# x of two chunks, and h of one, picked by one-hot matmuls in a recommendation tower

### Which function is being tuned?

```python
# e: [512, 39, 16], one row from each of 39 tables
z0 = einsum('bid,bjd->bdij', e, e).reshape(512, 16, 39 * 39)
cur0 = relu(einsum('bdk,kl->bld', z0, W0))        # W0: [1521, 128]
next_h, direct0 = split(cur0, 2, axis=1)          # 64 and 64
z1 = einsum('bid,bjd->bdij', e, next_h).reshape(512, 16, 39 * 64)
cur1 = relu(einsum('bdk,kl->bld', z1, W1))        # W1: [2496, 128]
z = concatenate([direct0, cur1], 1).sum(-1)       # [512, 192]
h = concatenate([z, dense_ctx], 1)
y = relu(relu(h @ W_top1 + b_top1) @ W_top2 + b_top2) @ W_top3
```

### What was edited?

Chunks 0 and 1 are gathered with eleven indirect DMAs each (three groups of 39 partitions, 11, 11 and 10 samples) and are no longer stored and loaded back. TensorE multiplies the gathered rows with one-hot matrices that VectorE builds by comparison, three matmuls for each position, and ScalarE copies the results to `x`; chunk 0's `h` is spread in the same way, by four matmuls and four copies. `e` has three buffers in place of two, and the gathers are issued in another order: chunks 0 to 3 and four gathers of chunk 4 stand ahead of the first load of a pair. Before its first pick TensorE multiplies zeros, 15 times.

```diff
@@ constants
 PARTS = 3
 GATHERS = 10
+PICKED = 2
+PICK_GATHERS = 11
...
-AHEAD = 6
+AHEAD = 4
+ES = 3
+WARM_UP = 15
@@ tower: buffers
-        e = sb("e", [P, 2, GATHERS * D])
-        x_rows = [nc.dram_tensor(f"x_rows{c}", [FR, NC], F32, kind="Internal").ap() for c in range(2)]
+        x_row_sb = sb("x_row_sb", [P, POS, P])
+        h_row_sb = sb("h_row_sb", [P, HB, P])
+        key_sb = sb("key_sb", [P, PARTS + 1])
+        pick_x = sb("pick_x", [P, PARTS, POS, P])
+        pick_h = sb("pick_h", [P, HB, P])
+        zeros = sb("zeros", [P, NC])
+        e = sb("e", [P, ES, PICK_GATHERS * D])
+        warm_ps = acc1[0]
+        h0_ps = h1_ps
+        x_ps = [h1_ps + [acc1[1]], [acc1[1], acc0[1]] + h1_ps[:3]]
@@ sync
+            sp.dma_start(x_row_sb[:, :, :], x_row.broadcast_to([P, POS, P])).then_inc(picks_in, 16)
+            sp.dma_start(key_sb[:, :], row_key).then_inc(picks_in, 16)
+            sp.dma_start(h_row_sb[:, :, :], h_row.broadcast_to([P, HB, P])).then_inc(picks_in, 16)
             sp.dma_start(w1_sb[:, :, :], w1).then_inc(w1_in, 16)
-            for c in range(CH):
+            for c in range(PICKED, CH):
...
@@ gpsimd
-            def load_x(c):
-                pool.wait_ge(x_stored[c], X_STORED)
-                for a in range(POS):
-                    pool.indirect_dma_start(
-                        out=x_at(c)[:, a, :], out_offset=None, in_=x_rows[c][0:F, :],
...
+            gather(1, 0, PICK_GATHERS)
+            gather(2, 0, GATHERS)
+            gather(3, 0, GATHERS)
+            gather(4, 0, AHEAD)
             pool.wait_ge(index_in, 16)
-            gather(1, 0, AHEAD)
-            for c in range(CH):
...
+            for m in range(1, CH // 2):
+                load_pair(m)
+                for c in (2 * m + 2, 2 * m + 3):
+                    if c < CH:
+                        gather(c, AHEAD if c % 2 == 0 else 0, GATHERS)
+                if 2 * m + 4 < CH:
+                    gather(2 * m + 4, 0, AHEAD)
@@ tensor
+            def pick(c):
+                pe.wait_ge(gathered[c], gathered_of(c))
+                for a in range(POS):
+                    if c == 1 and a >= 2:
+                        pe.wait_ge(h0_ready, a - 1)
+                    for r in range(PARTS):
+                        first = r * PICK_GATHERS * D
+                        width = min(PICK_GATHERS * D, NC - first)
+                        ins = nc.tensor.matmul(x_ps[c][a][:, first:first + width], pick_x[:, r, a, :],
+                                               e[:, c, 0:width], start=True, stop=True)
+                    ins.then_inc(x_mm[c], 1)
+
+            pe.wait_ge(zeroed, 1)
+            for n in range(WARM_UP):
+                nc.tensor.matmul(warm_ps[:, :], zeros[:, 0:P], zeros[:, :], start=True, stop=True)
+            pe.wait_ge(picks_ready, PARTS + 1)
+            pick(0)
             pe.wait_ge(w0_ready, 1)
             for k in range(U0):
                 contract0(0, k)
+            pe.wait_ge(x_ready[0], POS)
+            pe.wait_ge(h_ready, 1)
+            for b in range(HB):
+                nc.tensor.matmul(h0_ps[b][:, :], pick_h[:, b, :], h_direct[:, 0, :],
+                                 start=True, stop=True).then_inc(h0_mm, 1)
+            pick(1)
             pe.wait_ge(w1_in, 16)
...
@@ scalar
 (take_h)
+                if c == 0:
+                    for b in range(HB):
+                        act.wait_ge(h0_mm, b + 1)
+                        nc.scalar.activation(h[:, 0, b, :], h0_ps[b][:, :], ACT.Copy).then_inc(h0_ready, 1)
+                    return
...
+            def take_x(c):
+                for a in range(POS):
+                    act.wait_ge(x_mm[c], a + 1)
+                    nc.scalar.activation(x_at(c)[:, a, :], x_ps[c][a][:, :], ACT.Copy).then_inc(x_ready[c], 1)
+
+            take_x(0)
             take_h(0)
+            take_x(1)
@@ vector
+            nc.vector.memset(zeros[:, :], 0.0).then_inc(zeroed, 1)
...
+            dve.wait_ge(picks_in, 48)
+            for n in range(PARTS):
+                nc.vector.tensor_scalar(pick_x[:, n, :, :], x_row_sb[:, :, :], key_sb[:, n:n + 1], None,
+                                        ALU.is_equal).then_inc(picks_ready, 1)
+            nc.vector.tensor_scalar(pick_h[:, :, :], h_row_sb[:, :, :], key_sb[:, PARTS:], None,
+                                    ALU.is_equal).then_inc(picks_ready, 1)
```

More of the change, by code:

```diff
@@ L26 @@
 GATHERS = 10
+PICKED = 2
+PICK_GATHERS = 11
+IDS = PICKED * PICK_GATHERS + (CH - PICKED) * GATHERS
 TAIL_P = PARTS * F
@@ L70, with tower @@
 H1_AT, H2_AT, Y_AT, H1_DIRECT_AT = 4, 6, 8, 9
-def tower(nc, ids, table_starts, x_index, dense_t, table, w0a, w0b, w1, wt1, b1, wt2, b2, wt3, out):
+def tower(nc, ids, table_starts, x_index, x_row, h_row, row_key, dense_t, table, w0a, w0b, w1, wt1, b1, wt2, b2, wt3, out):
     with ExitStack() as ctx:
@@ L82, in sem @@
             return ctx.enter_context(nc.semaphore(name))
-        ids_sb = sb("ids_sb", [P, CH * GATHERS], I32)
-        starts_sb = sb("starts_sb", [P, CH * GATHERS], I32)
-        rows_sb = sb("rows_sb", [P, CH * GATHERS], I32)
+        ids_sb = sb("ids_sb", [P, IDS], I32)
+        starts_sb = sb("starts_sb", [P, IDS], I32)
+        rows_sb = sb("rows_sb", [P, IDS], I32)
         index_sb = sb("index_sb", [P, POS], I32)
+        x_row_sb = sb("x_row_sb", [P, POS, P])
[4 more added lines that the diff above has]
+        zeros = sb("zeros", [P, NC])
         w0_ij = sb("w0_ij", [P, TILES0, L])
@@ L126, in tower @@
         rows_ready = sem("rows_ready")
+        picks_in = sem("picks_in")
+        picks_ready = sem("picks_ready")
+        x_mm = [sem(f"x_mm{c}") for c in range(PICKED)]
+        x_ready = [sem(f"x_ready{c}") for c in range(PICKED)]
+        h0_mm = sem("h0_mm")
+        h0_ready = sem("h0_ready")
         zeroed = sem("zeroed")
-        gathered = [sem(f"gathered{s}") for s in range(2)]
-        x_stored = [sem(f"x_stored{s}") for s in range(2)]
+        gathered = [sem(f"gathered{s}") for s in range(ES)]
+        x_stored = [sem(f"x_stored{s}") for s in range(ES)]
         x_in = [[sem(f"x_in{s}_{a}") for a in range(POS)] for s in range(XS)]
-        x1_in = [sem(f"x1_in{a}") for a in range(POS)]
         h_in = [[sem(f"h_in{s}_{q}") for q in range(HB // 2)] for s in range(2)]
@@ L160, in x_at, with ids_at, gathered_of, stored_of @@
             return x[:, m % XS, :, first:first + NC]
-        GATHERED = 16 * GATHERS
+        def ids_at(c):
+            return c * PICK_GATHERS if c < PICKED else PICKED + c * GATHERS
+        def gathered_of(c):
+            return 16 * (GATHERS * (c // ES + 1) + (1 if c % ES < PICKED else 0))
+        def stored_of(c):
+            return X_STORED * (c // ES + (0 if c % ES < PICKED else 1))
+        def loaded_of(m):
+            return 16 * (m // XS + m % XS)
+        def spread_of(c):
+            return H_IN * (c // 2 + c % 2)
         X_STORED = 16 * (PARTS + 2)
@@ L170, in _ @@
             sp.dma_start(index_sb[:, :], x_index).then_inc(index_in, 16)
+            sp.dma_start(x_row_sb[:, :, :], x_row.broadcast_to([P, POS, P])).then_inc(picks_in, 16)
+            sp.dma_start(key_sb[:, :], row_key).then_inc(picks_in, 16)
+            sp.dma_start(h_row_sb[:, :, :], h_row.broadcast_to([P, HB, P])).then_inc(picks_in, 16)
             sp.dma_start(w1_sb[:, :, :], w1).then_inc(w1_in, 16)
-            for c in range(CH):
-                sp.wait_ge(gathered[c % 2], GATHERED * (c // 2 + 1))
-                rows = x_rows[c] if c < 2 else x_pair[c // 2][:, c % 2 * NC:(c % 2 + 1) * NC]
+            for c in range(PICKED, CH):
+                sp.wait_ge(gathered[c % ES], gathered_of(c))
+                rows = x_pair[c // 2][:, c % 2 * NC:(c % 2 + 1) * NC]
                 for r in range(PARTS):
@@ L177, in _ @@
                     sp.dma_start(rows[0:F, first:first + GATHERS * D],
-                                 e[r * F:(r + 1) * F, c % 2, :]).then_inc(x_stored[c % 2], 16)
+                                 e[r * F:(r + 1) * F, c % ES, 0:GATHERS * D]).then_inc(x_stored[c % ES], 16)
                 for n in range(2):
@@ L183, in _ @@
                         rows[:, first:first + D].rearrange("(j k) d -> j k d", k=TAIL_F),
-                        e[TAIL_P:TAIL_END, c % 2, at:at + TAIL_F * D].rearrange("j (k d) -> j k d", d=D),
-                    ).then_inc(x_stored[c % 2], 16)
+                        e[TAIL_P:TAIL_END, c % ES, at:at + TAIL_F * D].rearrange("j (k d) -> j k d", d=D),
+                    ).then_inc(x_stored[c % ES], 16)
             sp.wait_ge(y_ready, len(COLS))
@@ L192, in gather @@
             def gather(c, first, end):
-                if c >= 2 and first == 0:
-                    pool.wait_ge(x_stored[c % 2], X_STORED * (c // 2))
+                if c >= ES and first == 0:
+                    if c - ES < PICKED:
+                        pool.wait_ge(x_mm[c - ES], POS)
+                    else:
+                        pool.wait_ge(x_stored[c % ES], stored_of(c - ES))
```

(73 more changed lines are left out.)

### Where does the old version spend its time?

How to read it: one execution, slowest core, us unless ns; L and a number is a source line. 1 busy time by engine, 2 the same in 40 slices (tenths; PEclk the granted TensorE clock), 3 DMA queues, 4 the chain that set the end, 5 groups by cost and what they waited for, 6 DMA issues and landing times.

```text
span 453.2 us, 2757 instructions
## 1 busy us (share of the span) xinstructions
PE 398.2 (88%) x936; PEld 177.6 (39%) x936; DVE 295.5 (65%) x275; ACT 26.6 (6%) x47; POOL 259.6 (57%) x211
## 2 busy tenths in 40 slices
PE   0015799099999999999999999999999999999997
PEld 0002344044444444444444444444444444444445
DVE  1021684087759778787787878787887877788300
ACT  1000000000000000000000000000000000000212
POOL 5777778788878888878885888588505000000000
PEclk9998699679999999999999999999999999999998
DMA  8143632615291565066505750575147403131000
GB/s 281 35 119 47 177 57 60 208 39 104 58 256 30 107 221 117 5 119 220 105 12 99 231 103 14 93 235 85 32 84 238 80 16 69 24 57 37 0 0 0
DMA packets 26400, 43.92 MB, mean 97 GB/s; under 512 B 7265, under 2 KB 12465, under 8 KB 26258
## 3 DMA queue, kind: packets, MB, share of 16 engines
q10 hardware_dynamic: 10896, 18.77, 21.4%
q0 software_dynamic: 10960, 22.30, 17.5%
q1 hardware_dynamic: 4530, 2.68, 2.0%
HBM read 25.66 MB, written 1.28 MB: 59 GB/s over the span
## 4 chain that ended last, share of the span: by engine, by line
PE 79%; POOL 14%; issue 4%; DMA 2%; DVE 0%; ACT 0%; DVEq 0%
PE acc L261 56%; PE acc L249 19%; POOL e L197 11%; POOL x L205 2%; PE acc L282 2%; PE h_ps L272 2%; DMA x<-x_pair,index_sb 1%; DMA starts_sb<-table_starts 1%; PE acc L291 0%; POOL x L216 0%; DVE prod L405 0%; POOL rows_sb L223 0%; DVE zin_b L435 0%; ACT cur L360 0%; ACT h_sb L371 0%
## 5 line engine op out<-in xcount | busy, mean ns | idle before, releaser
L261 PE MATMUL acc<-prod,w_sb 128*128 128x512 f32 x640 | 280.0, 596 | 8.3 <-DVE prod L422 8.3
L422 DVE TENSOR_TENSOR prod<-x,h 128x1024 f32<-128x1024 f32 x160 | 194.3, 1224 | 68.7 <-PE acc L261 31.1
L197 POOL DMA_INDIRECT e<-table,rows_sb x160 | 201.7, 1261 | 48.7 <-issue 47.9
L261 PEld LDWEIGHTS acc<-prod,w_sb 128*128 128x128 f32 x640 | 122.2, 191 | 163.2 <-issue 163.1
L249 PE MATMUL acc<-prod,w_sum 128*128 128x512 f32 x224 | 103.5, 615 | 44.3 <-DVE prod L405 44.3
L405 DVE TENSOR_TENSOR prod<-x 128x1024 f32<-128x1024 f32 x48 | 58.2, 1224 | 51.6 <-DMA x<-x_rows,index_sb 20.9
L249 PEld LDWEIGHTS acc<-prod,w_sum 128*128 128x128 f32 x224 | 44.1, 198 | 100.6 <-issue 99.3
L216 POOL DMA_INDIRECT x<-x_pair,index_sb x35 | 47.4, 1354 | 33.5 <-DVE prod L422 23.8
L346 ACT ACTIVATE h_direct<-acc 128x512 f32<-128x512 f32 x16 | 9.6, 597 | 216.6 <-PE acc L249 216.6
L435 DVE TENSOR_REDUCE zin_b<-cur 128x32 f32<-128x512 f32 x16 | 10.9, 680 | 14.6 <-ACT cur L360 14.6
L360 ACT ACTIVATE cur<-acc 128x512 f32<-128x512 f32 x16 | 9.6, 597 | 172.6 <-PE acc L261 172.6
(11 more groups left out here) (13 smaller groups left out, 11.3 us busy)
## 6 DMA issues: line engine op xcount, KB each, us to landing
h<-h_direct ACTq DMA_DIRECT2D x64, 256.0 KB, 5.9
e<-table,rows_sb POOLq DMA_INDIRECT x160
w_sb<-w SPq DMA_DIRECT2D x1, 1280.0 KB, 8.6
x_pair<-e SPq DMA_DIRECT2D x42, 24.4 KB
x<-x_pair,index_sb POOLq DMA_INDIRECT x35, 5.7
wt_sb<-wt ACTq DMA_DIRECT2D x1, 512.0 KB, 8.4
w_ij<-w0a ACTq DMA_DIRECT2D x1, 448.0 KB, 4.1
w_ji<-w0b ACTq DMA_DIRECT2D x1, 448.0 KB, 8.8
```

The source lines that it names most:

```text
L197: pool.indirect_dma_start(out=e[:, c % 2, k * D:(k + 1) * D], out_offset=None, in_=table, in_offset=bass.IndirectOffsetOnAxis(ap=rows_sb[: ...
L261: ins = nc.tensor.matmul(acc1[c % 2][:, :], w1_sb[:, t, :], prod[:, u % RING, n, :], start=(t == 0), stop=(t == TILES1 - 1))
L422: nc.vector.tensor_tensor(prod[:, u % RING, :, :], x_at(c)[:, a, :].unsqueeze(1).broadcast_to([P, 2, NC]), h[:, c % 2, 2 * q:2 * q + 2, :] ...
```

### How fast was the old version?

| what | us |
|---|---|
| median of 3 runs | 455.14 (454.53 to 455.65) |
| the profiled execution: its time, its span | 455.36, 453.2 |
| TensorE (PE) busy | 398.2 (88%) |
| VectorE (DVE) busy | 295.5 (65%) |
| GpSimd (POOL) busy | 259.6 (57%) |
| ScalarE (ACT) busy | 26.6 (6%) |

### Faster or slower?

Run time went down by 2.8%.

| what | before | after |
|---|---|---|
| median, us | 455.32 (454.53 to 455.65) | 442.92 (442.39 to 443.48) |
| ratio, 95% interval | | 0.972 (0.9701 to 0.9738) |
| span of the profiled execution, us | 453.2 | 440.9 |
| TensorE busy, us | 398.2 | 421.9 |

The account below looks back on a forecast made before the run. TensorE bounds the kernel from 91.12 us on, after waiting for the pair's load behind GpSimd's issues. Contraction 12.5 us earlier: 455.1 - 12.5 gives 442.6; predicted 442.5 us, between 436.5 and 446.5.

Parts of the forecast that it names:

- this path: Before chunk 2: GpSimd's indirect DMAs delay the pair's load; 46 issues for 56 bring the contraction 12.5 us earlier.
- How many microseconds an issue is worth: GpSimd's row ahead of the pair's load: 1.39 us per issue, 46 issues ending near 67.5 us.
- The store was tight: Chunk 3's store, with only four gathers behind it: pair's load taken at 68.7 us, the row's end near 67.5.
- restart just as slowly: Contraction after the idle time: slow again, 9.23 us against 6.01; avoiding that would take 3.2 us more off.
- TensorE was there in time: Ahead of chunk 2: TensorE done at 72.5 us, idle some 6 us, so the pair's load still ends last.
- A chunk's pick: TensorE's picks for chunks 0 and 1: 7.5 us allowed for each chunk, in narrow pieces with weight loads.
- keep the early clock up: Multiplied zeros before the first pick: they only keep TensorE's early clock up, off the path; no size given.
- The way to slower: Picks at halved rate, 15 us each, layer 0 and h doubled: chunk 2 near 93 us, time 457; slower 0.03.

### Why was the prediction right, and where a step of it missed?

**The cause.** The kernel is faster because GpSimd issues ten indirect DMAs fewer ahead of the load of the first pair (chunks 2 and 3), 46 in place of 56: ten loads of x are gone, two gathers came in, and two gathers of chunk 4 now stand behind that load. With ten such issues put back, fetching 64-byte rows into a buffer that nobody reads, and every pick by matmul kept, the kernel took 455.9 us, against 455.1 of the kernel before and 442.9 of the changed one; with five, 448.6. The prediction named this path, and it holds. A part of the gain is the new order's: with the two gathers ahead of the load again it started 1.3 us later, and the kernel took 446.0 us. The third buffer of `e` was not tried by itself; in the kernel before, the issues up to that load followed each other with pauses of at most 0.31 us, but for one of 0.81 us with the index arithmetic, so no wait for a buffer was there to be saved.

**How many microseconds an issue is worth: this step failed.** The prediction took GpSimd's mean, 1.39 us for each of 56 issues before, had the remaining 46 end near 67.5 us, and the pair's load start at 68.7. They ended at 70.27, and the load started at 71.32, 9.9 us earlier than before and not 12.5. A mean over the whole row mixed two sorts. After a pause of 0.30 us, an issue takes 0.95 us alone and up to 1.97 beside a two-input multiplication of VectorE. In the kernel before, one of the loads that went and a gather beside VectorE:

```profile
24.51 0.95 POOL L205 DMA_INDIRECT x<-x_rows,index_sb  x1 [0.31 <-issue]
...
33.31 1.97 POOL L197 DMA_INDIRECT e<-table,rows_sb  x1 [0.30 <-issue]
```

The timeline of the changed kernel, GpSimd and VectorE:

```profile
58.46 1.41 POOL L237 DMA_INDIRECT e<-table,rows_sb  x1 [0.30 <-issue]
59.64 1.23 DVE L495 TENSOR_TENSOR prod<-x,h 128x1024 f32<-128x1024 f32 x1 [0.59 <-DMA h<-h_direct]
60.17 1.51 POOL L237 DMA_INDIRECT e<-table,rows_sb  x1 [0.30 <-issue]
61.26 1.23 DVE L495 TENSOR_TENSOR prod<-x,h 128x1024 f32<-128x1024 f32 x1 [0.40 <-PE acc L294]
...
65.58 0.95 POOL L237 DMA_INDIRECT e<-table,rows_sb  x1 [0.30 <-issue]
66.83 0.94 POOL L237 DMA_INDIRECT e<-table,rows_sb  x1 [0.30 <-issue]
```

Counted over the rows ahead of the pair's load, by whether a multiplication overlaps: before, 32 issues alone at 0.95 us and 24 beside VectorE at 1.235; after, 22 alone at 0.95 and 24 beside it at 1.303. No issue alone took over 1.10 us; that it is the multiplication which lengthens the others is read from this overlap, as no run takes it away. What went away, net, was ten issues of the cheap sort, 0.95 + 0.30 = 1.25 us each: 12.5 us and not 13.9, 1.4 less. The put-back issues cost 1.2 each. And the 24 beside VectorE became longer by 0.068 us each, 1.6 us in all, for which the prediction had no term; why they did is not shown. The two together, 3.0 us, account to within 0.3 us for the row's end at 70.27 us in place of 67.5. The Trainium skill's page "SBUF — State Buffer", section "Who interferes with whom", says that a VectorE instruction with two SBUF inputs contends with a GpSimd instruction that reads SBUF; the trace agrees in kind, as an issue takes its row numbers from SBUF (`rows_sb` in the lines above) and took 0.95 us alone against 1.303. The same section reports that `tensor_tensor`, which these multiplications are, was not seen to stall a DMA issued from GpSimd; here the issue itself is longer beside one, and the measurement decides.

**The store was tight, as said.** The load waited 1.06 us for chunk 3's store, of which 0.30 is the usual pause: the store held it 0.76 us behind the row, where 1.2 were allowed. With six gathers ahead of the load in place of four it started at 72.62 us with no wait, and the time was 446.0 us.

**What made up for the missing microseconds.** That the total came out 0.4 us from the forecast is luck: other terms made up for the one that fell short. The load started 2.6 us less early than forecast; in its place stand 0.54 us from load to contraction, 0.95 in that contraction (8.28 us for 9.23; the prediction had it restart just as slowly), and 0.92 behind the last eviction, where both kernels run the same instructions and the granted clock was 1.00 for 0.69. Nothing shows that these come from the change: among the runs of the changed kernel with one edit, load to contraction took 9.65 to 10.30 us, that contraction 7.67 to 9.13, and the part behind the last eviction 6.57 to 8.04.

**TensorE was there in time, with more to spare than forecast.** TensorE was expected to be through with its earlier work at 72.5 us (the terms as written add up to 72.4), with some 6 us of idle time ahead of chunk 2; it was 69.8 and 10.9, although chunk 0's rows landed at 19.7 us and not at 18.9. A chunk's pick had been allowed 7.5 us; they took 6.3 and 4.5. With the first pick made 8.25 us late, TensorE still idled 6.1 us there, though the time rose to 446.1 us, as chunk 3's store held the load up longer, the load landed more slowly, and the contraction and the end ran at a lower granted clock; why the store was later is not shown. With chunk 0's `h` spread by DMAs again TensorE was 3.2 us later at chunk 2, the load 0.5 us earlier, and the time 444.1 us. In that run's profiled execution, 2.2 us longer than the changed kernel's, 1.4 us lie behind the last eviction, at a granted clock of 0.62.

**The zeros are worth nothing here.** They lie off the path, as forecast: without them the kernel took 442.6 us, against 442.9 with them. That they "keep the early clock up" was wrong, though. They end at 17.0 us, and TensorE idles 2.74 us until chunk 0's rows land; the first pick then takes 6.3 us, against 6.2 without any zeros, and 4.5 with 28 multiplications of zeros in place of 15, which reach up to it.

**The way to slower** (picks at half speed, 15 us each, and TensorE at chunk 2 near 93 us) was far off: the picks took 6.3 and 4.5 us, and TensorE would have had to lose over 10.9 us before it ended last.

### What carries over to other kernels?

Where an engine's row of issues ends last, price an issue by the rows of the stretch it leaves: the ones in a quiet stretch are the cheap ones, and a mean over the row overstates what their removal brings. Then ask whether the issues that stay keep their price: here they became longer. Work that is moved to an idle engine is free only up to the wait ahead of which it stands; read that wait (10.9 us here) before paying for anything that makes the engine earlier. And look at what follows the shortened row: here the store of chunk 3 ended 0.76 us behind the row, and with TensorE made later it held the load up by 3.9 us (4.15 less the usual 0.30), at a time when a spread of `h` was under way.

### What did the runs show of the hardware that was not expected?

A pause of 2.74 us took the whole benefit of 15.5 us of matmuls: the 30 instructions of a pick took 6.3 us after it, as after 19.5 us of idleness (6.2), and 4.5 us after none. After a pause of 1.94 us, in the run with `h` spread by DMAs, they took 4.6 (23.10 + 1.03 - 19.55). The mean granted clock over 20 to 27 us was 0.76 in the changed kernel; without zeros the table prints 1.00 for the same stretch although the pick was as slow, so that number does not show a slow start where TensorE had done nothing yet.

The last 28 short matmul instructions are the same in all these kernels and yet took 3.22 us in the changed kernel, at a granted clock of 1.00, 4.33 in the kernel before, at 0.69, and 4.78 with `h` spread by DMAs, at 0.62. Each kernel was profiled once, so what decides which it is is not shown.
